# Context halves ahead of the root of x's variance on GpSimd, and VectorE's slice work between the last sums, in a gated attention and routed-spline kernel

**Profile.** The page is one execution under the profiler, slowest core; times in us unless marked ns, Lnnn a source line. Parts: engine busy times, 40 slices in busy tenths (PEclk is TensorE's granted clock), DMA queues, the critical chain, the costliest instruction groups (busy, mean ns, idle before and its releaser), DMA issues.

```text
span 588.5 us, 10858 instructions
## 1 busy us (share of the span) xinstructions
PE 459.7 (78%) x3576; PEld 368.3 (63%) x3576; DVE 488.4 (83%) x1087; ACT 372.4 (63%) x687; POOL 401.2 (68%) x525
## 2 busy tenths in 40 slices
PE   1999898989898898989898989898865774676400
PEld 1988687868686877878787868686853542222100
DVE  3339689898988989898989898988997588999990
ACT  1468396968687787768696968687664668223200
POOL 2124859787787878787879787787846530667784
PEclk9999799999999999999999999999995866768755
DMA  7741261725343453616181625333000000000083
GB/s 289 265 179 37 97 227 55 269 106 217 145 179 144 180 193 131 259 63 251 78 318 58 266 108 216 145 144 143 2 2 0 1 2 0 5 4 6 6 310 126
DMA packets 19386, 76.87 MB, mean 131 GB/s; under 512 B 6064, under 2 KB 7040, under 8 KB 17280
## 3 DMA queue, kind: packets, MB, share of 16 engines
q1 hardware_dynamic: 17376, 75.73, 33.8%
q0 software_dynamic: 1664, 0.43, 0.4%
q10 hardware_dynamic: 288, 0.00, 0.0%
HBM read 42.17 MB, written 33.98 MB: 129 GB/s over the span
## 4 chain that ended last, share of the span: by engine, by line
POOL 32%; DVE 27%; PE 21%; issue 15%; ACT 3%; DMA 1%; POOLq 1%; DVEq 0%; ACTq 0%
DVE ST L1384 7%; POOL CTXL L574 6%; POOL RR L592 5%; DVE X L1334 5%; POOL out_dram L702 4%; PE PS L987 4%; PE PS L1038 4%; POOL VAR L587 3%; DVE XH L1553 3%; POOL CTXH L572 3%; PE PS L1040 3%; PE PS L1039 3%; POOL WV L589 3%; PE PS L974 3%; DVE CAND L1417 2%
## 5 line engine op out<-in xcount | busy, mean ns | idle before, releaser
L974 PE MATMUL PS<-CT,XT 128*128 128x128 f32 x1024 | 136.5, 279 | 2.1 <-ACT XT L739 2.0
L739 ACT ACTIVATE SG<-PS,GB 128x512 f16<-128x512 f32 x128 | 98.6, 776 | 53.8 <-PE PS L987 52.7
L974 PEld LDWEIGHTS PS<-CT,XT 128*128 128x128 f32 x1024 | 123.9, 191 | 8.6 <-ACT XT L739 4.8
L1334 DVE SCALAR_TENSOR_TENSOR X<-PS,COEF,X 128x512 f32<-128x512 f32 x128 | 92.1, 738 | 37.8 <-PE PS L1040 34.2
L987 PE MATMUL PS<-IDENT,XH 128*128 128x128 f32 x512 | 80.4, 282 | 22.4 <-issue 17.3
L1365 DVE COPY_PREDICATED XH<-KBITS,XH 128x1024 f32<-128x1024 int32 (+2 forms) x192 | 88.9, 534 | 3.3 <-DVE XH L1365 0.2
L987 PEld LDWEIGHTS PS<-IDENT,XH 128*128 128x128 f32 x512 | 62.4, 144 | 42.1 <-issue 28.7
L803 ACT ACTIVATE JUNK<-X 128x1024 bf16<-128x1024 f32 x64 | 67.3, 1051 | 30.1 <-DVE X L1334 30.1
L1384 DVE BATCH_NORM_STATS2 ST<-X 128x6 f32<-128x512 f32 x128 | 81.7, 682 | 4.0 <-DMA X<-in_x_dram 4.0
L702 POOL DMA_INDIRECT out_dram<-XH,IDX x52 | 61.5, 1182 | 32.8 <-DVE XH L1563 18.2
L739 ACT ACTIVATE XT<-PS 128x512 f32<-128x512 f32 x128 | 74.2, 600 | 15.1 <-PE PS L953 13.4
(11 more groups left out here) (166 smaller groups left out, 910.0 us busy)
## 6 DMA issues: line engine op xcount, KB each, us to landing
X<-in_x_dram SPq DMA_DIRECT2D x16, 2048.0 KB, 8.1
out_dram<-X SPq DMA_DIRECT2D x64, 512.0 KB, 2.9
CTX<-in_ctx_dram SPq DMA_DIRECT2D x16, 512.0 KB, 5.6
out_dram<-XH,IDX POOLq DMA_INDIRECT x52, 2.1
SLOPE<-L_ffn_spline_slopes_dram SPq DMA_DIRECT2D x1, 64.0 KB, 4.7
XN<-_L_ffn_spline_bases_dram SPq DMA_DIRECT2D x1, 64.0 KB, 2.2
XN<-L_ffn_spline_slopes_dram SPq DMA_DIRECT2D x1, 64.0 KB, 2.2
G<-in_g_xattn_dram ACTq DMA_DIRECT2D x1, 0.5 KB, 2.8
```

The source lines that it names most:

```text
L739: nc.scalar.activation(out, source, function, **more).then_inc(bank_free, 1)
L974: mm = nc.tensor.matmul(keys[:, i, :], XT[:, c % 4, i * P:(i + 1) * P], CT[:, c, :], start=False, stop=(c == NC - 1 and i == R - 1))
L1334: nc.vector.scalar_tensor_tensor(X[:, k, i, cols], OB[n % 2], COEF[:, i:i + 1], X[:, k, i, cols], ALU.mult, ALU.add, accum_out=OSUM[:, i, ...
```

**Old kernel.**

| | us |
|---|---|
| median of 3 runs | 592.5 (589.5 to 594.13) |
| the profiled execution | 590.35 |
| its span in the profile | 588.5 |
| VectorE busy | 488.4 (83%) |
| TensorE matmuls busy | 459.7 (78%) |
| GpSimd busy | 401.2 (68%) |
| ScalarE busy | 372.4 (63%) |
| one step in the middle, from 202.00 to 229.55 us | 27.55 |
| in that step: TensorE, VectorE, GpSimd, ScalarE busy | 24.97, 25.05, 22.17, 21.22 |

**Task.**

```python
x = x + tanh(g_xattn[0]) * xattn(layernorm(x), ctx, mask)   # softmax(q k^T / sqrt(D)) @ ctx
x = x + tanh(g_ffn[0]) * ffn(layernorm(x), gamma, beta, bases, slopes, scale)

# in ffn, for each row, with xf = layernorm(x) * gamma + beta:
cluster = argmax(sign(xf) @ cluster_sigs.T)
tile    = argmax(sign(xf) @ tile_sigs.T, inside the cluster)      # one of 64
x_slice = xf[16 columns of the tile]
tile_min, tile_max = extremes of x_slice over all rows of the tile
u       = clip((x_slice - tile_min) / (tile_max - tile_min), 0, 1)
delta   = spline(u, bases[tile], slopes[tile]) * scale[tile]
out     = x + delta in the tile's 16 columns, 0 elsewhere
```

**Modification.** On GpSimd, a step now splits the context before it takes the root of x's variance. In the step with the last readout (of the 16th batch) it computes the readout's coefficient before it normalises rows. On VectorE, the slices and the running extremes, which stood ahead of the first sum, now stand before and after the seventh sum in the ordinary steps; in the step with the last readout they stay after the sums. In the step after that one, which has the last normalisation, they keep their place too, and VectorE takes one of GpSimd's two row groups there.

```diff
@@ first_rows (GpSimd)
-                    for i in range(R - 2):
+                    for i in range(R - 3 if last_at(st, 2) else R - 2):
@@ step (GpSimd)
                 x1_statistics(st)
+                if last_at(st, 1):
+                    coefficient(st)
                 first_rows(st)
-                coefficient(st)
+                if not last_at(st, 1):
+                    coefficient(st)
                 centre_context(st)
...
                     first_output(st)
+                split_context(st)
                 x_rstd(st)
-                split_context(st)
                 chain.end(st)
@@ last_row (VectorE)
+                    if last_at(st, 2):
+                        nc.vector.tensor_scalar(normed_rows(st, 2)[:, R - 3, :], X[:, st.row_slot(2), R - 3, :],
+                                                RR[:, 1, R - 3:R - 2], NMR[:, R - 3:R - 2], ALU.mult,
+                                                ALU.add).then_inc(normed, 1)
@@ step (VectorE)
                 x_stats(st, 0)
-                if not last_at(st, 1):
+                if last_at(st, 2):
                     slices(st)
                     run_slices(st)
                 add_readout(st, 0)
...
                 x_stats(st, 3)
+                if not (last_at(st, 1) or last_at(st, 2)):
+                    slices(st)
                 add_readout(st, 6)
+                if not (last_at(st, 1) or last_at(st, 2)):
+                    run_slices(st)
                 add_readout(st, 7)
                 if last_at(st, 1):
                     slices(st)
```

**Effect.** The kernel now needs 3.8% less time.

The changed kernel takes 569.65 us (median of 4 runs, 567.78 to 570.07) against 592.06 us before (4 runs): a ratio of 0.9617, with a 95% interval from 0.9573 to 0.9661. The profiled execution took 569.81 us, its span is 568.0 us.

The account below looks back on a forecast made before the run. The prediction took a loop between VectorE and GpSimd to bound each step. Thirteen steps gaining 0.1 us give 1 to 2 us, the end 2.29 and about 1: some 5 us in all, so 587.5 us, range 577 to 598.

Parts of the forecast that it names:

- the bias gets back 1.7 us a step: VectorE's softmax bias, held 1.91 us until GpSimd's low context half ends, was to regain about 1.7 us a step.
- the halves delay the statistics: On GpSimd, the context halves run after the root and delay the next statistics; no separate size given.
- the slices would meet the low half: On VectorE, the moved slices' first operation may be held by GpSimd's low context half, up to 2.4 us.
- nearly all gains would be spent again: In each ordinary step, new idle time and a new hold use up nearly all gains, leaving 0.1 us.
- slices 1.3: VectorE's slices, moved from where XN took 1.11 us against 0.23, run unhindered: gain 1.3 us a step.
- old waits 1.8: VectorE's sums wait for TensorE 1.8 us a step in the old kernel; this idle time counted as gain.
- new waits 3.1: VectorE's new idle time each step, with the first sum waiting for the coefficient: cost 3.1 us.
- new hold 1.8: VectorE's slices, in their new place, are held by GpSimd's low half: cost 1.8 us a step.
- the end would give some 3 us: Last steps: the earlier coefficient removes VectorE's 2.29 us wait, and the row moved to VectorE gives about 1 us.
- The strongest way to the other side: Low half and root both hold VectorE's slices; last sum 1 us later each step, time 603 us; no separate chance.

**Why the prediction was wrong.**

The main cause of the outcome is the new place of the context halves on GpSimd. With that edit alone the kernel took 561.62 us against 591.43 us, and its ordinary step 25.8 us against 27.55. The move of VectorE's slices, which alone took 586.70 us, made that worse: both edits together took 569.86 us, because the slices' holds rise from 1.21 to 1.45 us a step and the waits of the sums from 1.75 to 2.45 us (a hold is time for which a VectorE instruction stands still behind one of GpSimd). The edits at the end changed nothing that can be seen: the whole change takes 569.65 us.

- **That the bias gets back 1.7 us a step** was right: 1.91 to 0.16 us, and with the halves' move alone the step fell by just 1.75 us. But the prediction priced only half of the reason. In the kernel before, VectorE and GpSimd reached the next normalisation together: GpSimd's factors were ready 10.43 us after the last sum, and VectorE's row began 10.46 us after it. So freeing the bias alone gains nothing. When the low half stayed in its place but was cut into four, the bias took 0.23 us, VectorE then waited 1.71 us for GpSimd's factors, and the kernel took 617.24 us: 28.0 us a step where TensorE's clock held, about 30.2 us where it fell. The halves' move pays because it also lets the next statistics start right behind the last sum; with it alone the two times are 8.71 and 8.75 us. That the halves delay the statistics was in the prediction, with no price of its own.
- **That the slices would meet the low half** was right: their first product took 1.66 us in place of 0.21. The hold is 1.45 us, where the prediction had 1.8.
- **That nearly all gains would be spent again** is the step that failed. The forecast set gains of 4.8 us (bias 1.7, slices 1.3, old waits 1.8) against 4.9 us (new waits 3.1, new hold 1.8), which as written is a loss of 0.1 us and was put down as a gain of 0.1. The gains measure 4.79 us (bias 1.75, slices and extremes 1.28, old waits 1.76) and the costs 3.90: the new waits of the sums are 2.45 us, not 3.1, and the hold 1.45, not 1.8. The difference is 0.9 us a step, and 0.97 was measured, about 13 us over the 13 steps from batch 2 to batch 15, in which the lead over the old kernel grew by 13.9 us (from 7.64 to 21.56). Two terms, each off by 20%, were the whole of a difference between two sums of nearly equal size. Part of the reason shows in the traces: before, GpSimd began its rows 0.17 us after VectorE's row (202.21 and 202.04), now it begins 0.42 us ahead (217.10 and 217.52), so the coefficient behind them comes 0.3 us earlier for VectorE (3.06 us after the start of its row, against 3.36), and its wait is 1.10 us.
- **The first two batches had no term at all**, and gave 7.6 us. There the halves had stood between VectorE's last sum and the first statistics as well; one of VectorE's constants, 8 values wide, took 2.31 us beside the low half, and takes 0.17 now. TensorE, left with 3.07 busy us of 6, was then granted a mean of 0.57 of its clock for 8 us; in the changed kernel it stays at 1.00. How much of the 7.6 us is the clock was not measured apart; 3.9 us are there at the first root, before the clock falls, so it is some 3.7 us at most.
- **That the end would give some 3 us** was wrong. The coefficient's wait of 2.29 us was there, but half of it went with the halves (1.11 us with their move alone). When the rest went, the eighth sum, paced by TensorE, came 0.43 us earlier, and the span was the same (568.0 and 567.9 us).
- **The strongest way to the other side**, that the root would hold the slices as well, did not come about: the second operation of the slices took 0.23 us and was done before the root began.

What stays open: in no run was GpSimd's path cut while the bias stayed held. That a freed bias alone gains nothing is shown; that a shorter path of GpSimd alone would gain nothing is not, and is only to be expected from the two engines' arriving together.

**What to carry to other kernels.**

Before a move is priced by its average, list what a nearly full engine loses in one step, each hold and each wait with its size. The step was this list plus a constant in four kernels, and an error of 0.65 us in one entry was two thirds of what a step gained. When two engines reach a meeting point together, freeing one of them gains nothing, and here it lost, because TensorE then paused and its clock fell; look for the edit that shortens both. And time an edit's parts apart: one half of this change was worth 30 us alone, and the other half took 8 of them back.

**What the runs showed of the hardware.**

- A VectorE instruction with two operands in SBUF, four values wide or 64, waited for the GpSimd instruction that ran and then took its turn, and so did a plain copy; the two engines alternated instruction by instruction. Beside GpSimd's low half cut into four pieces of 0.7 us, three small instructions lasted 0.69, 0.66 and 0.72 us, no less in all than the three beside one piece of 2.39 us (1.66, 0.23 and 0.16). Reductions with one operand in SBUF ran free: 0.22 and 0.21 us beside GpSimd's centring of the context of 1.12 us, in the kernel before.
- It works the other way as well: beside VectorE's predicated copies, GpSimd's instructions of four values took 1.27 and 1.03 us in place of 0.20 and 0.23 (in the kernel with the low half in pieces in its old place).
- VectorE's sums, with one operand in PSUM, were not held: one that ran beside the high half in the kernel before took 0.75 us, like the others.
- A pause of TensorE can be paid twice. Behind 3.07 busy us of 6, and behind 3.59 of 6, its granted clock fell for several us to a mean of 0.57 and 0.61, for most of them to its level of 1.2 GHz (0.50). In the kernel with the pieces in the old place, this happened in eight of 13 steps, and those were about 2.2 us longer than the five in which it did not. The Trainium skill, page "TensorE: Matmul & The Clock Gate", section "Part 1: The HAM clock gate", says that the clock has a half rate and a full rate, set by how busy TensorE has recently been; these traces agree.
